# An attention and mixture-of-experts block in which the dense expert's split weights are kept over its last tiles

**Trace summary.** How to read it: one execution, slowest core, us unless ns; L and a number is a source line. 1 busy time by engine, 2 the same in 40 slices (tenths; PEclk the granted TensorE clock), 3 DMA queues, 4 the chain that set the end, 5 groups by cost and what they waited for, 6 DMA issues and landing times.

```text
span 1821.5 us, 37878 instructions
## 1 busy us (share of the span) xinstructions
PE 1718.3 (94%) x11508; PEld 1383.0 (76%) x11508; DVE 1318.5 (72%) x2928; ACT 1123.2 (62%) x1955; POOL 599.2 (33%) x867
## 2 busy tenths in 40 slices
PE   5999999999999999975999999999998888989998
PEld 3667666666666666644888988889888888878987
DVE  6788888888888888866555565555657677687887
ACT  5777777777777777752555555555555555435553
POOL 4234444555444455433000000000001222587563
PEclk9999999999999999987999999999999999999999
DMA  5233333333333333233644445444445545699985
GB/s 191 76 111 117 117 127 120 105 126 115 113 120 124 121 107 124 93 134 122 225 149 139 161 130 169 147 141 161 128 156 180 174 166 196 226 311 301 306 289 176
DMA packets 213814, 286.53 MB, mean 157 GB/s; under 512 B 14205, under 2 KB 161661, under 8 KB 213757
## 3 DMA queue, kind: packets, MB, share of 16 engines
q1 hardware_dynamic: 193548, 244.38, 41.0%
q0 software_dynamic: 12288, 33.57, 5.5%
q10 hardware_dynamic: 7920, 7.87, 1.3%
HBM read 194.80 MB, written 90.96 MB: 157 GB/s over the span
## 4 chain that ended last, share of the span: by engine, by line
PE 42%; POOL 4%; issue 4%; ACT 1%; DMA 1%; DVE 1%; SPq 0%; DVEq 0%; ACTq 0%; POOLq 0%
PE y L1326 15%; PE gate L1306 13%; PE up L1306 13%; POOL picked L1234 3%; PE tp_e L1289 2%; ACT w_hi L1375 1%; POOL picked L1258 1%; POOL slot_rows L261 1%; DVE h_full L1494 0%; DMA slot_rows<-stages,idx_s 0%; ACT h_hi L1399 0%; DMA stages<-xn_rows 0%; DMA picked<-slot_rows,idx 0%; DVE res L1472 0%; DVE h_lo L1498 0%
## 5 line engine op out<-in xcount | busy, mean ns | idle before, releaser
L568 DVE TENSOR_REDUCE negm<-s_ps 128x2 f32<-128x512 f32 x512 | 328.6, 683 | 94.3 <-PE s_ps L804 92.0
L739 ACT ACTIVATE prob<-st_ps 128x512 f32<-128x512 f32 x512 | 281.0, 607 | 17.9 <-PE st_ps L814 16.4
L828 PE MATMUL pv<-prob,v_and_one 128*32 128x256 f32 x2048 | 270.7, 385 | 0.0
L1220 POOL TENSOR_TENSOR w_lo<-w_raw,w_hi 128x1024 fp32r<-128x1024 f32 x15 | 35.6, 2374 | 653.2 <-ACT w_hi L1375 653.2
L1326 PE MATMUL y<-w_hi,h_hi 128*128 128x256 f32 x824 | 237.9, 289 | 8.2 <-DVE h_lo L1498 8.2
L1399 ACT CAST h_hi<-h_full 128x512 fp32r<-128x512 f32 (+1 forms) x236 | 133.2, 564 | 177.8 <-DVE h_full L1494 177.7
L751 ACT CAST k_rows<-tp 64x512 fp32r<-64x512 f32 x256 | 148.8, 581 | 150.2 <-PE tp L793 147.1
L1326 PE MATMUL y<-w_lo,h_hi 128*128 128x256 f32 x824 | 236.9, 288 | 0.0
L1326 PE MATMUL y<-w_hi,h_lo 128*128 128x256 f32 x824 | 236.8, 287 | 0.0
L1393 ACT ACTIVATE act_g<-gate 128x512 f32<-128x512 f32 (+1 forms) x236 | 128.3, 544 | 160.0 <-PE up L1306 159.0
L1498 DVE TENSOR_TENSOR h_lo<-h_full,h_hi 128x512 fp32r<-128x512 f32 (+1 forms) x236 | 177.6, 752 | 65.4 <-ACT h_hi L1399 65.4
(11 more groups left out here) (195 smaller groups left out, 3635.9 us busy)
## 6 DMA issues: line engine op xcount, KB each, us to landing
w_raw<-in_L_ffn_ew SPq DMA_DIRECT2D x129, 512.0 KB, 4.4
w_raw<-in_L_ffn_sw SPq DMA_DIRECT2D x48, 512.0 KB, 6.1
slot_rows<-zeros SPq DMA_DIRECT2D x43, 512.0 KB, 3.1
c_in<-in_ctx SPq DMA_DIRECT2D x32, 512.0 KB, 3.5
rows<-slot_rows SPq DMA_DIRECT2D x28, 512.0 KB, 3.9
slot_rows<-y_out SPq DMA_DIRECT2D x28, 512.0 KB, 3.0
x_in<-in_x SPq DMA_DIRECT2D x32, 256.0 KB, 2.7
x_res<-in_x SPq DMA_DIRECT2D x32, 256.0 KB, 2.9
```

The lines of the kernel that those rows point to most:

```text
L568: v.tensor_reduce(negm[:, j, mine], s_ps[:, a * HALF:(a + 1) * HALF].rearrange("p (h s) -> p h s", h=2), AX.X, ALU.max, negate=True).then_ ...
L739: a.activation(prob[:, s % 2, cols], st_ps[:, cols], ACT.Exp).then_inc(exp_done, 1)
L828: last = t.matmul(pv[at, h // R, :], v_cols[p][:, kt, h, :], prob[:, u % 2, c0:c0 + S], start=(kt == 0), stop=(kt == J - 1))
```

**Old kernel.**

- time, median of 3 runs: 1823.3 us (1821.08 to 1824.35)
- span of the profiled execution: 1821.5 us
- TensorE busy: 1718.3 us (94%)
- VectorE busy: 1318.5 us (72%)
- ScalarE busy: 1123.2 us (62%)
- GpSimd busy: 599.2 us (33%)
- DMA traffic: 286.53 MB, mean 157 GB/s
- loads of the dense weights: 48 of 512.0 KB, median 6.1 us from issue to landing

**Task.**

```python
def _L0_ffn_ref(x, sw1, sw2, sw3, ew1, ew2, ew3, rw, rb):
    shared = einsum('bth,hd->btd', silu(einsum('btd,dh->bth', x, sw1)) * einsum('btd,dh->bth', x, sw2), sw3)
    ...                       # softmax of x @ rw + rb, the two best of 8, their gates normalised
    h = silu(einsum('btd,edh->beth', x, ew1)) * einsum('btd,edh->beth', x, ew2)
    routed = einsum('betd,bte->btd', einsum('beth,ehd->betd', h, ew3), gates)
    return shared + routed

x = x + _L0_xattn_ref(ctx_2048, _layernorm(x), L0_xattn_b, itok_Bx1_68_817)
x = x + _L0_ffn_ref(_layernorm(x), ...)      # everything float32; 256 features, 512 hidden
```

**Patch.** Of the dense tiles at the end, n = 45 and n = 46 load and split the weights, one into each buffer. The 12 tiles from n = 47 on load only their rows and use the split weights that lie in their buffer. ScalarE and VectorE leave out the parts of the split for those tiles, and TensorE leaves out the waits for them. To this end TensorE's first pair of dense tiles (n = 46 and 47) stands ahead of its loop as straight code, and the loop begins one pair later. In the diff BACK is 46; the last two pieces shown are those of ScalarE, and VectorE has the same two changes.

```diff
+    KEPT = BACK + 1
...
             def load(n, p, src, row, arrays, w=T):
-                row, used, split = sp.snap(row), sp.snap(n - 1), sp.snap(2 * (n - 1))
+                row, used = sp.snap(row), sp.snap(n - 1)
                 wait_for(sp, turned, used)
                 sp.dma_start(rows[p][:, 0:w // P, :], rows_of(src, row, w)).then_inc(rows_ld[p], 16)
+                if arrays is None:
+                    return
+                split = sp.snap(2 * (n - 1))
                 wait_for(sp, w_lo_ready, split)
                 wait_for(sp, w3_lo_ready, used)
                 load_weights(sp, w_raw[p], w_ld[p], arrays)
...
-            def load_shared(g, n, p):
-                load(n, p, xn_dram, g * T, shared_w)
+            def load_shared(g, n, p, keep=False):
+                load(n, p, xn_dram, g * T, None if keep else shared_w)
...
-                load_shared(n - ROUTED, n, n % 2)
+                load_shared(n - ROUTED, n, n % 2, keep=n >= KEPT)
...
-                    load_shared(AFTER + 2 * i + p, BACK + 2 + 2 * i + p, p)
+                    load_shared(AFTER + 2 * i + p, BACK + 2 + 2 * i + p, p, keep=True)
...
-                    if hc == 0:
+                    if hc == 0 and not kept:
                         pe.wait_ge(w_lo_ready, 2 * n + part + 1)
                         pe.wait_ge(w_hi_ready, 3 * n + part + 1)
...
-                pe.wait_ge(w3_lo_ready, n + 1)
-                pe.wait_ge(w_hi_ready, 3 * n + 3)
+                if not kept:
+                    pe.wait_ge(w3_lo_ready, n + 1)
+                    pe.wait_ge(w_hi_ready, 3 * n + 3)
...
-            with pe.Fori(BACK // 2, LAST) as i:
-                tile(i, 0)
-                tile(i, 1)
-            tile(LAST, 0, final=True)
-            down(LAST, 0, T)
+            tile(BACK // 2, 0)
+            tile(BACK // 2, 1, kept=True)
+            with pe.Fori(BACK // 2 + 1, LAST) as i:
+                tile(i, 0, kept=True, kept_before=True)
+                tile(i, 1, kept=True, kept_before=True)
+            tile(LAST, 0, final=True, kept=True, kept_before=True)
+            down(LAST, 0, T, kept=True)
...
-                    if w == T and hc > 0 and not final:
+                    if w == T and hc > 0 and not kept_after:
                         w_part(*after, hc - 1)
...
-            tile(BACK // 2, 0, store=PAST)
-            tile(BACK // 2, 1, store=PAST)
+            tile(BACK // 2, 0, store=PAST, kept_after=True)
+            tile(BACK // 2, 1, store=PAST, kept_after=True)
...
```

More of the change, by code:

```diff
@@ L1193, in _ @@
                 if BACK + 2 + g < N:
-                    load_shared(AFTER + g, BACK + 2 + g, g % 2)
+                    load_shared(AFTER + g, BACK + 2 + g, g % 2, keep=True)
                 if g + 1 < GROUPS:
@@ L1290, in turn, with gate_up @@
                 last.then_inc(turned, 1)
-            def gate_up(i, p, hc, w):
+            def gate_up(i, p, hc, w, kept):
                 n = 2 * i + p
@@ L1309, in gate_up, with down @@
                 last.then_inc(up_done, 1)
-            def down(i, p, w):
+            def down(i, p, w, kept=False):
                 n = 2 * i + p
-                pe.wait_ge(w3_lo_ready, n + 1)
-                pe.wait_ge(w_hi_ready, 3 * n + 3)
+                if not kept:
+                    pe.wait_ge(w3_lo_ready, n + 1)
+                    pe.wait_ge(w_hi_ready, 3 * n + 3)
                 wait_for(pe, y_ready, 2 * n)
@@ L1329, in down, with tile @@
                     last.then_inc(y_done, 1)
-            def tile(i, p, w=T, w_before=T, w_after=T, first=False, final=False):
+            def tile(i, p, w=T, w_before=T, w_after=T, first=False, final=False, kept=False, kept_before=False):
                 before, after = ((i - 1, 1), (i, 1)) if p == 0 else ((i, 0), (i + 1, 0))
-                gate_up(i, p, 0, w)
+                gate_up(i, p, 0, w, kept)
                 if not first:
-                    down(*before, w_before)
+                    down(*before, w_before, kept_before)
                 if not final:
@@ L1338, in tile @@
                 for hc in range(1, HC):
-                    gate_up(i, p, hc, w)
+                    gate_up(i, p, hc, w, kept)
             turn(0, 0, T)
@@ L1386, in put, with tile @@
                     act.dma_start(rows_of(slots_dram, (n + store) * T), y_out[p][:]).then_inc(y_st[p], 16)
-            def tile(i, p, w=T, w_before=T, w_after=T, first=False, final=False, store=None):
+            def tile(i, p, w=T, w_before=T, w_after=T, first=False, final=False, store=None, kept_after=False):
                 n = 2 * i + p
@@ L1430, in _ @@
             tile(BACK // 2 - 1, 1, w_before=HALF)
-            tile(BACK // 2, 0, store=PAST)
-            tile(BACK // 2, 1, store=PAST)
+            tile(BACK // 2, 0, store=PAST, kept_after=True)
+            tile(BACK // 2, 1, store=PAST, kept_after=True)
             with act.Fori(BACK // 2 + 1, LAST) as i:
-                tile(i, 0, store=PAST)
-                tile(i, 1, store=PAST)
-            tile(LAST, 0, final=True, store=PAST)
+                tile(i, 0, store=PAST, kept_after=True)
+                tile(i, 1, store=PAST, kept_after=True)
+            tile(LAST, 0, final=True, store=PAST, kept_after=True)
             put(LAST, 0, T, None)
@@ L1487, in finish_last, with tile @@
                     v.tensor_tensor(res[2][:, half, :], res[2][:, half, :], y_out[0][:, half, :], ALU.add).then_inc(res_ready, 1)
-            def tile(i, p, w=T, w_before=T, w_after=T, final=False, between=(), group=()):
+            def tile(i, p, w=T, w_before=T, w_after=T, final=False, between=(), group=(), kept_after=False):
                 n = 2 * i + p
@@ L1614, in _ @@
             dve.wait_ge(gates_ready, 1)
-            tile(BACK // 2, 0, group=combine(0, 0))
-            tile(BACK // 2, 1, between=combine(0, 1), group=combine(1, 0))
+            tile(BACK // 2, 0, group=combine(0, 0), kept_after=True)
+            tile(BACK // 2, 1, between=combine(0, 1), group=combine(1, 0), kept_after=True)
             with dve.Fori(BACK // 2 + 1, LAST) as i:
                 at = i - BACK // 2
-                tile(i, 0, group=combine(at, 1))
-                tile(i, 1, group=combine(at + 1, 0))
+                tile(i, 0, group=combine(at, 1), kept_after=True)
+                tile(i, 1, group=combine(at + 1, 0), kept_after=True)
             at = GROUPS // 2 - 2
-            tile(LAST, 0, final=True, between=combine(at, 1), group=combine(at + 1, 0))
+            tile(LAST, 0, final=True, between=combine(at, 1), group=combine(at + 1, 0), kept_after=True)
             finish_last()
```

**Forecast.** TensorE was taken to bound the last stage except where it waits, losing 12.7 us; 2.4 + 2 + 3 = 7.4 us won, less 0.9, gave about 6.5: 1823.3 - 6.5 = 1816.8 us, range 1807.5 to 1823.0.

**After the run.** The edit hardly moved the run time (-0.33%).

The changed kernel takes 1816.93 us (median, 1815.88 to 1818.04); the kernel before took 1823.93 us beside it. The ratio is 0.9967 with a 95% interval of 0.9955 to 0.9978: 7.0 us faster by the medians, 6.0 us by the ratio, 4.0 to 8.2 us by its interval. The span of the profiled execution goes from 1821.5 to 1816.2 us.

What follows compares the result with a forecast made beforehand.

Steps and rivals of the forecast that it cites:

- Where the gain lies: Last stage: TensorE bounds it at 17.53 us a full tile; only the stretch where TensorE waits, losing 12.7 us, can gain.
- The traffic as a cause: Gathers at the dense stage's start: less weight traffic shortens landings, 5.35 to about 3 us, and perhaps gather issues; 2.4 + 2 us.
- VectorE's 3.7 us of work a tile: Dense tiles where TensorE waits: VectorE reaches its combines with 3.7 us less work, so buffers come free earlier; 3 us.
- GpSimd's work as a fixed length: GpSimd's chain where TensorE waits: order of work stays, with 11.64 us of weighing for the last group between gathers.
- TensorE's clock: Stretch where TensorE waits: the forecast's sum has no term for the granted clock.
- The straight code ahead of TensorE's loop: Pair of tiles that TensorE runs ahead of its loop: a cost of 0.9 us was allowed.

**Why the time fell, and what the prediction had right and wrong.**

The main cause is VectorE's subtraction for the split, 1.23 us three times a tile, in tiles in which VectorE also combines and GpSimd gathers and weighs. With the subtractions alone put back into the changed kernel, without loads or casts, the ratio to the kernel before is 0.9995 (0.9986 to 1.0004): the whole gain of 7.0 us is gone. With the weight loads alone put back it is 0.9966, and the gain stays whole.

**The size.** The prediction said 1816.8 us, 6.5 us less; measured were 1816.93 us and 7.0 us less (6.0 by the ratio). The size was met, but by terms that were partly wrong and happened to add up.

**Where the gain lies: right.** It said that most of the last stage, the 14 dense tiles, is bound by TensorE at 17.53 us a tile and gains nothing, and that the gain can only come from the first tiles, where TensorE waits. From the start of the dense stage to the seventh tile it took 117.87 us before and 111.21 after; the period stayed at 17.53 us, and the 154.4 us from there to the end of the span stayed too.

**The traffic as a cause: wrong.** It gave 2.4 us to shorter landings of the gathers and 2 us to shorter gather instructions, both through less DMA traffic. With the loads taken away and the split kept, the kernel took 1822.71 us beside 1822.71 us for the kernel before, and the gather instructions were as long as before (up to 2.70 us). The landing on which the last combine of the stretch waits didn't shorten much either: from the issue of its last gather until VectorE went on there were 5.7 us before (1647.82 to 1653.52) and 5.1 us after (1642.59 to 1647.69), where 5.35 us had been expected to become about 3. Another landing, on the chain of waits of the changed kernel, took 6.20 us. The weight traffic does lengthen some landings: with the loads alone put back VectorE went on 5.2 us after the last gather of an earlier group, in the changed kernel 2.8 us after it. But by the trace that cost some 1.2 us in the stretch, which the timed runs can't tell from nothing. A DMA share of 0.94 over the stretch was taken for a cause of the waits in it, and it was not: over the same 45 us the share was 0.99 with the loads alone put back, and the gain stayed, and 0.65 with the split kept and the loads gone, and there was no gain.

**VectorE's 3.7 us of work a tile: right in kind, too small.** The three subtractions that VectorE no longer does in a tile were put at 3 us, as earlier release of buffers. They are the whole gain. An operation of the same 1.21 us with one operand in the subtraction's place loses 10.5 us in the stretch (over 13 tiles from the head of the last stage), where the changed kernel loses 7.1 and the kernel with the subtractions 12.9. So about half (3.4 of 5.8 us by the traces, 2.2 of 5.1 us by the timed ratios) the sum costs too, in tiles in which VectorE has no slack; the rest comes with the subtraction alone.

**GpSimd's work as a fixed length: the step that was missed.** The prediction took GpSimd's 11.64 us of weighing over unchanged. It is 8.40 us after the change, 7.69 us with the loads alone put back, and 11.65 us with the subtractions alone put back. The long gather instructions are the same story: 5.4 us beyond their usual length with the subtractions, 1.2 us without. GpSimd's order of work did stay, but its times followed VectorE's subtractions. With GpSimd's weighing moved to a later place, the changed kernel took 1810.57 us and the kernel before 1817.02 us. So the waits that the change left were for the most part GpSimd's order. And the subtractions still cost 6.45 us: by the traces 4.1 us at the new place of the weighing, and 2.5 us in the first six tiles, where GpSimd still gathers.

**TensorE's clock: left out.** The sum had no term for it. Behind its long waits TensorE was granted 0.50 of its clock (1.2 GHz) for 3.41 us, twice in the first six tiles before and once after, so some 1.7 us of the 6.66 us won there are clock and not waiting.

**The straight code ahead of TensorE's loop: not seen.** The pair of tiles written out ahead of the loop was given 0.9 us. Between 1540 us and the end TensorE's waits for issue are 1.8 us, once, in both kernels.

**The rest of the loss.** Over 13 tiles from the head of the last stage TensorE lost 13.7 us before, measured against 17.53 us for each full tile. The change took 6.6 us of it (to 7.1 us); moving the weighing in the changed kernel took 5.6 more (to 1.5 us). Two things stay open: what share of VectorE's cost comes from the second operand and what from the written elements, and how much of the half that the sum also costs is VectorE's own time and how much reaches TensorE through GpSimd.

**What to carry to other kernels.**

An engine that is busy for 80% of a stretch (VectorE here, 36.41 of 45 us), and off the critical path nearly all the time, still has a price where it must also serve work that comes in bursts: look for the tiles in which it never idles, and take work out of those. Before a wait is put down to traffic because the DMA share is high, look at whether instructions of GpSimd on the way to it (gathers, elementwise work) get longer exactly when VectorE runs back to back. And a sum that comes out right is no sign that its terms are: here only putting back the loads alone, and the subtractions alone, told them apart. (The casts weren't put back alone; with them beside the subtractions the ratio was 0.9997, without them 0.9995.)

**What the runs showed of the hardware.**

An operation of VectorE and one of GpSimd stretch each other. Eight multiplications on GpSimd took 11.65 us beside VectorE's subtractions of two SBUF operands, and 9.20 us beside sums of one operand that are as long (1.21 us). Over all runs it was 10.35 to 11.81 us with the subtractions and 7.69 to 9.16 us with neither. The other way round, four operations of VectorE with two SBUF operands took 5.95 us while GpSimd's two additions ran (2.41 and 2.46 us), where the same four take 1.67 us elsewhere. The Trainium skill, "SBUF — State Buffer", section "Who interferes with whom", says that a VectorE instruction with two SBUF inputs contends with a GpSimd instruction that reads SBUF, and that one with at most one SBUF input, outside of certain modes, doesn't. By the same page, section "SBUF: two separate sides", whichever starts first holds the other up entirely. The lengths measured here agree in direction with the first of these; the second isn't read from them.

GpSimd's gather instructions were held up as well: up to 2.70 us where 0.95 is usual, in the kernel before, with the split put back without loads, and with the subtractions alone put back. That these are long because of what VectorE does beside them, and not because of a full DMA system, is shown by the loads: with them alone put back, the long ones took 0.9 us beyond their usual length in all, against 5.4 us with the subtractions alone. By which way the subtractions reach the gather instructions, no run here shows.
